# A decoder layer: projection stages of ScalarE and VectorE one place or step later, and another order at the change from self to cross attention

### What is the reference?

```python
x = x + self_attention(layernorm(x))                 # rotary q, k
    # qk = q.k ; dist2 = |q|^2 + |k|^2 - 2 qk
    # scores = scale * qk*qk / (dist2 + 1e-5), causal, softmax, @ v, @ Wo
x = x + cross_attention(layernorm(x), ctx, ctx)      # band of +-64 keys, softmax, @ v, @ Wo + bo
x = x + ffn(layernorm(x))                            # gated; activations rounded to 16 bits with a global
                                                     # maximum each, weights to 4 bits in blocks of 32
```

### Which lines change?

In the self jobs the high part (its copy and its square) moves from the place behind the squares to the end of the step, the middle part one place later into the next step and the low part one step later. In the cross jobs the high part moves from the start of the step to the place behind the squares; in jobs that lie in cross attention the remainder, the middle part, the low part and the store come a half step (one unit) or more later. The normalisation is cut in two halves, put into two steps or units. The block scales of the weights are three stages in three units of cross attention instead of one in self step 30, and their use on GpSimd three units later. ScalarE copies the turned output of self attention (copy_onT) after the squares of the next step instead of at the end of its own. In the interleaved part ScalarE, GpSimd and SyncE lose their lag of one unit, and VectorE leaves out unit 1.

```diff
     def self_job(g, s):
         put("vector", s - 2, "a", "statistics", "self", g)
-        put("scalar", s - 2, "m", "deviations", "self", g)
-        put("vector", s - 2, "b", "normalise", "self", g)
+        put("scalar", s - 2, "b", "deviations", "self", g)
+        for half in range(2):
+            put("vector", s - 2 + half, "b", "normalise", "self", g, half)
...
-            put("scalar", s + 2 + 2 * n, "m", "high", "self", g, n)
+            put("scalar", s + 2 + 2 * n, "b", "high", "self", g, n)
             put("gpsimd", s + 3 + 2 * n, "a", "rest", g, n)
-            put("scalar", s + 3 + 2 * n, "b", "middle", "self", g, n)
-            put("gpsimd", s + 4 + 2 * n, "a", "low", "self", g, n)
+            put("scalar", s + 4 + 2 * n, "m", "middle", "self", g, n)
+            put("gpsimd", s + 5 + 2 * n, "a", "low", "self", g, n)
...
-        put("scalar", s + 6, "a", "high_norms", g)
+        put("scalar", s + 6, "b", "high_norms", g)
         put("vector", s + 6, "b", "split_norms", g)
-        put("scalar", s + 7, "m", "middle_norms", g)
+        put("scalar", s + 7, "b", "middle_norms", g)
...
+    def cross_part(kind, g, s, late):
+        put("scalar", s + late, "b" if late else "m", "high", kind, g, 0)
+        put("vector", s + 2 * late, "b", "remainder", kind, g)
+        put("scalar", s + 1 + 2 * late, "m", "middle", kind, g, 0)
+        put("gpsimd", s + 2 + late, "a", "low", kind, g, 0)
+        put("sync", s + 3 + late, "b", "store", kind, g)
     def ctx_job(g, s):
         late = 0.5 if s >= SELF_UNITS else 0
-        put("vector", s + late, "a", "add_v", g)
+        put("vector", s + late, "b" if late else "a", "add_v", g)
         put("tensor", s + 1, "b", "multiply", "ctx", g, 0)
-        put("scalar", s + 1 + late, "a", "high", "ctx", g, 0)
-        put("vector", s + 1 + late, "b", "remainder", "ctx", g)
-        put("scalar", s + 2 + late, "m", "middle", "ctx", g, 0)
-        put("gpsimd", s + 3, "a", "low", "ctx", g, 0)
-        put("sync", s + 4, "b", "store", "ctx", g)
+        cross_part("ctx", g, s + 1, late)
     def xq_job(g, s):
-        put("vector", s - 2, "a", "statistics", "xq", g)
-        put("scalar", s - 2, "m", "deviations", "xq", g)
-        put("vector", s - 2, "b", "normalise", "xq", g)
+        put("vector", s - 2, "b" if late else "a", "statistics", "xq", g)
+        put("scalar", s - 2 + 2 * late, "b", "deviations", "xq", g)
+        for half in range(2):
+            put("vector", s - 2 + 2 * late + half * (1 - late), "b", "normalise", "xq", g, half)
...
-        put("vector", s + late, "a", "copy_xT", "xq", g)
+        put("vector", s + late, "b" if late else "a", "copy_xT", "xq", g)
...
-    put("vector", 30, "a", "weight_steps")
-    put("gpsimd", 48, "b", "dequantise")
+    for i in range(3):
+        put("vector", 47.5 + i / 2, "b", "weight_steps", i)
+    put("gpsimd", 49.5, "b", "dequantise")
...
+DRAIN = {
+    "tensor": (0, 1, 2, 3, 4, 5, 6),
+    "scalar": (0, 1, 2, 3, 4, 5, 6),
+    "vector": (0, 2, 3, 4, 5, 6, 7),
+    "gpsimd": (0, 1, 2, 3, 4, 5, 6),
+    "sync": (0, 1, 2, 3, 4, 5, 6),
+}
...
-            behind = 0 if engine == "tensor" else 1
...
-                if behind <= c < behind + 7:
-                    self_step(SELF_UNITS + c - behind, lambda place: None)
+                if c in DRAIN[engine]:
+                    self_step(SELF_UNITS + DRAIN[engine].index(c), lambda place: None)
                 cross_step(c, lambda place: taken("cross", c, place))
...
             taken("a")
             logarithm(u)
             squares(u)
+            copy_onT(u - 6)
             taken("m")
             reciprocals(u)
             exps(u - 3)
             copy_o(u - 4)
             taken("b")
-            copy_onT(u - 5)
```

More of the change, by code:

```diff
@@ L92, in ctx_job @@
         put("tensor", s, "b", "values", "ctx", g)
-        put("vector", s + late, "a", "add_v", g)
+        put("vector", s + late, "b" if late else "a", "add_v", g)
         put("tensor", s + 1, "b", "multiply", "ctx", g, 0)
-        put("scalar", s + 1 + late, "a", "high", "ctx", g, 0)
-        put("vector", s + 1 + late, "b", "remainder", "ctx", g)
-        put("scalar", s + 2 + late, "m", "middle", "ctx", g, 0)
-        put("gpsimd", s + 3, "a", "low", "ctx", g, 0)
-        put("sync", s + 4, "b", "store", "ctx", g)
+        cross_part("ctx", g, s + 1, late)
     def xq_job(g, s):
         late = 0.5 if s >= SELF_UNITS else 0
-        put("vector", s - 2, "a", "statistics", "xq", g)
-        put("scalar", s - 2, "m", "deviations", "xq", g)
-        put("vector", s - 2, "b", "normalise", "xq", g)
+        put("vector", s - 2, "b" if late else "a", "statistics", "xq", g)
+        put("scalar", s - 2 + 2 * late, "b", "deviations", "xq", g)
+        for half in range(2):
+            put("vector", s - 2 + 2 * late + half * (1 - late), "b", "normalise", "xq", g, half)
         put("gpsimd", s, "b", "bias_x", g)
         put("tensor", s, "b", "turn", "xq", g)
-        put("vector", s + late, "a", "copy_xT", "xq", g)
+        put("vector", s + late, "b" if late else "a", "copy_xT", "xq", g)
         put("tensor", s + 1, "b", "multiply", "xq", g, 0)
[L110 to L114, removed]
+        cross_part("xq", g, s + 1, late)
     put("tensor", 0, "b", "norms", 1)
@@ L144 @@
 FIRST = {
-    "vector": (("zero_keys",), ("statistics", "self", 0), ("scale",), ("normalise", "self", 0), ("statistics", "self", 1), ("normalise", "self", 1),
+    "vector": (("zero_keys",), ("statistics", "self", 0), ("scale",), ("normalise", "self", 0, 0), ("normalise", "self", 0, 1), ("statistics", "self", 1),
+               ("normalise", "self", 1, 0), ("normalise", "self", 1, 1),
                ("value_ones",), ("rotate", 0, 0), ("rotate", 0, 1), ("rotate", 0, 2), ("rotate", 0, 3), ("split_norms", 0), ("join_norms", 0),
@@ L424, in statistics, with normalise @@
             last.then_inc(aggr_done, 1)
[L426 to L430, removed]
+        def normalise(K, g, half):
+            if half == 0:
+                dve.wait_ge(rstd_done, norm_of(K, g) + 1)
+                if K == "xq":
+                    dve.wait_ge(xT_ready["self"], g + 1)
+            for b in range(2 * half, 2 * half + 2):
                 last = dve.tensor_scalar(xn[:, g * GB + b, :], t["x"][:, g * GB + b, :], meanvar[:, b, 0:1], rstd[:, b:b + 1],
                                          ALU.subtract, ALU.mult)
-            last.then_inc(xn_done, 1)
+            if half == 1:
+                last.then_inc(xn_done, 1)
         def rotate(g, i):
@@ L490, in join_norms @@
                                      op1=ALU.add).then_inc(npart_done, 1)
-        return dict(scale=lambda: t["scale"](dve), make_band=lambda: t["make_band"](dve), zero_keys=lambda: t["zero_keys"](dve), value_ones=lambda: t["value_ones"](dve), weight_steps=lambda: t["weight_steps"](dve), statistics=statistics, normalise=normalise,
+        return dict(scale=lambda: t["scale"](dve), make_band=lambda: t["make_band"](dve), zero_keys=lambda: t["zero_keys"](dve), value_ones=lambda: t["value_ones"](dve), weight_steps=lambda i: t["weight_steps"](dve, i), statistics=statistics, normalise=normalise,
                     rotate=rotate, copy_xT=copy_xT, copy_v=copy_v, remainder=remainder, add_v=add_v, split_norms=split_norms, join_norms=join_norms)
@@ L675, in value_ones, with weight_steps @@
             dve.memset(t["v_self"][HALF * e:HALF * (e + 1), :, :, :, 16 * e + HD:16 * e + HD + 1], 1.0).then_inc(t["v_set"], 1)
[L677 to L684, removed]
+    def weight_steps(dve, i):
+        if i == 0:
+            dve.wait_ge(t["ffn_loaded"], 48)
+            dve.tensor_reduce(wabs[:, :], blocks, AX.X, ALU.max, apply_absolute_value=True).then_inc(deq, 1)
+        if i == 1:
+            dve.wait_ge(deq, 1)
+            dve.tensor_scalar(wscale[:, :], wabs[:, :], 1.0 / 7.0, 1e-12, ALU.mult, ALU.max).then_inc(deq, 1)
+        if i == 2:
+            dve.wait_ge(deq, 2)
+            dve.reciprocal(winv[:, :], wscale[:, :]).then_inc(deq, 1)
     def dequantise(pool):
```

### What did one profiled run look like?

The page is one execution under the profiler, slowest core; times in us unless marked ns, Lnnn a source line. Parts: engine busy times, 40 slices in busy tenths (PEclk is TensorE's granted clock), DMA queues, the critical chain, the costliest instruction groups (busy, mean ns, idle before and its releaser), DMA issues.

```text
span 405.5 us, 9287 instructions
## 1 busy us (share of the span) xinstructions
PE 310.6 (77%) x3371; PEld 207.5 (51%) x3371; DVE 298.9 (74%) x649; ACT 250.0 (62%) x466; POOL 172.0 (42%) x175
## 2 busy tenths in 40 slices
PE   0856787797777787978579987899999869964067
PEld 0422555575555665656455664576767534321067
DVE  5754877975658958568368877789788757999972
ACT  1236878877586888584337655676776655858050
POOL 9134868875696888876002023191111200400000
PEclk9978589778898898686899998999999969989559
DMA  7446674375228385534023534252321000000003
GB/s 228 139 106 183 166 184 116 106 175 140 78 67 217 92 206 148 134 78 131 1 65 94 143 100 123 60 148 71 118 65 55 2 0 0 0 0 1 0 2 103
DMA packets 48845, 38.97 MB, mean 96 GB/s; under 512 B 36992, under 2 KB 41984, under 8 KB 48800
## 3 DMA queue, kind: packets, MB, share of 16 engines
q1 hardware_dynamic: 48800, 38.38, 35.3%
HBM read 28.15 MB, written 10.22 MB: 95 GB/s over the span
## 4 chain that ended last, share of the span: by engine, by line
PE 45%; DVE 25%; issue 11%; ACT 10%; POOL 6%; DMA 2%; ACTq 0%; DVEq 0%; SPq 0%; POOLq 0%
PE banks L1142 7%; PE banks L518 5%; PE banks L1154 4%; PE banks L826 4%; PE banks L1449 4%; PE banks L810 3%; PE banks L1462 3%; DVE F_part L1503 3%; PE banks L1125 3%; PE banks L1128 3%; DVE h L431 3%; DVE C_rowmax L1287 2%; PE banks L843 2%; POOL S_score L947 2%; ACT S_recip L903 2%
## 5 line engine op out<-in xcount | busy, mean ns | idle before, releaser
L947 POOL TENSOR_TENSOR S_score<-S_score,S_recip 128x768 f32<-128x768 f32 x32 | 58.2, 1819 | 24.6 <-ACT S_recip L903 24.0
L957 POOL TENSOR_SCALAR_AFFINE_SELECT S_score<-S_score 64x512 f32<-64x512 f32 x64 | 43.2, 675 | 6.8 <-POOL S_score L947 0.2
L1287 DVE TENSOR_REDUCE C_rowmax<-banks 128x4 f32<-128x512 f32 x64 | 43.8, 685 | 3.1 <-PE banks L1128 1.5
L1142 PE MATMUL banks<-early,S_recip 128*128 128x128 f32 x256 | 42.8, 291 | 2.6 <-DVE S_recip L1296 2.6
L810 PE MATMUL banks<-S_krows,S_qrows 78*64 78x128 bf16 x768 | 33.8, 249 | 14.3 <-ACT S_score L896 11.5
L1201 ACT ACTIVATE S_recip<-banks,C_rowmax 128x128 f32<-128x128 f32 x64 | 23.6, 369 | 33.9 <-DVE S_recip L1296 33.9
L1209 ACT ACTIVATE C_probT<-banks 128x512 f32<-128x512 f32 x64 | 38.1, 595 | 9.4 <-PE banks L1142 8.5
L810 PEld LDWEIGHTS banks<-S_krows,S_qrows 78*64 78x64 bf16 x768 | 28.4, 129 | 23.2 <-issue 10.8
L1449 PE MATMUL banks<-F_hT,wT 128*128 128x512 f32 x72 | 35.4, 650 | 2.9 <-DVE F_hT L1550 2.2
L1142 PEld LDWEIGHTS banks<-early,S_recip 128*128 128x128 f32 x256 | 27.4, 143 | 16.2 <-issue 10.5
L1296 DVE TENSOR_TENSOR S_recip<-C_rowmax,banks 128x384 f32<-128x384 f32 x64 | 35.0, 548 | 0.9
(11 more groups left out here) (155 smaller groups left out, 679.8 us busy)
## 6 DMA issues: line engine op xcount, KB each, us to landing
S_krows<-rows_self SPq DMA_DIRECT2D x32, 288.0 KB
S_qrows<-rows_self SPq DMA_DIRECT2D x16, 288.0 KB
S_qrows<-rows_cross SPq DMA_DIRECT2D x16, 288.0 KB
S_krows<-rows_cross SPq DMA_DIRECT2D x16, 288.0 KB
rows_self<-P_self_part SPq DMA_DIRECT2D x32, 128.0 KB, 2.7
rows_cross<-P_cross_part SPq DMA_DIRECT2D x32, 128.0 KB, 3.6
x_sb<-in_x SPq DMA_DIRECT2D x4, 256.0 KB, 6.3
context<-in_ctxT SPq DMA_DIRECT2D x4, 256.0 KB, 4.6
```

What stands on the lines that cost most here:

```text
L947: pool.tensor_tensor(s, s, recip[:, n % 2, :, :, :], ALU.mult).then_inc(mul_done, 1)
L957: pool.affine_select(out=part, in_=part, compare_op=ALU.is_ge, fill=MASKED, base=0, pattern=[[0, 2 * PAIRS], [-1, HALF]], channel_multipli ...
L1142: last = nc.tensor.transpose(p_t[n % 2][:, j, :], shifted[n % SHIFTS][:, j, :], t["ident"][:, :])
L1287: dve.tensor_reduce(rowmax[n % 2][:, :], p_s[n % 2][:, :, :], AX.X, ALU.max).then_inc(max_done, 1)
```

### How fast was the old version?

| what | value |
|---|---|
| median of 3 runs | 406.24 us (404.42 to 406.25) |
| profiled execution: its own time, its span | 407.36 us, 405.5 us |
| busy over the span: TensorE, VectorE, ScalarE, GpSimd | 310.6, 298.9, 250.0, 172.0 us |
| busy in 100 to 150 us (self attention): same order | 39.04, 35.29, 38.74, 39.27 of 50 us |
| busy in 200 to 250 us (cross attention): same order | 43.27, 37.34, 27.72, 7.60 of 50 us |
| busy in 250 to 300 us (cross attention): same order | 48.87, 40.71, 35.22, 16.80 of 50 us |
| mean granted TensorE clock | 0.874 of full speed |

### What was expected?

The bound was taken to be the order in which each engine waits, no single busy engine. Gains of 4, 3, 4 and 2.5 us sum to 13.5, less some 40% leaves 8: 398 us, 390 to 406 with 8 chances in 10.

### Faster or slower?

The kernel now needs 3.6% less time.

The changed kernel takes 392.88 us in the median of its four runs (fastest 391.08), the kernel before 405.78 us in the median of four; beside the experiments the latter took 406.55 us (13 runs) and 407.35 us (7 runs). The ratio on record is 0.964, 95% interval 0.9585 to 0.9695: faster by 3.6%; the two medians alone would give 0.968. The forecast was 398 us in 390 to 406. The profiled execution of the changed kernel took 393.35 us with a span of 391.5 us (before 407.36 and 405.5).

What follows compares the result with a forecast made beforehand.

Steps and rivals of the forecast that it cites:

- three kinds of waits on ScalarE: Mostly self attention: ScalarE's waits for rotation, projections and turned output, put behind ready work, give about 4, 3 and 4 us.
- the wait for the rotation: ScalarE waited 22.8 us in total; two or three waits now behind ready reciprocal and exponential give about 4 us.
- the waits for the projections: ScalarE waited 9.9 us in total; four in self attention, ending later than the scores, give about 3 us.
- the copy of the turned output: ScalarE waited 9.6 us for the turned output; half, 4 us, should go, as scores are written just before the transpose.
- The transition, 2.5 us: ScalarE idles 2.57 and 3.56 us before the first cross shifts while exponentials queue behind them; 2.5 us counted as gain.
- The next wait takes back some 40%: With VectorE, GpSimd and TensorE each above 70% busy, other waits take some 40% of 13.5 us, leaving 8 us.
- Cross attention hides most of what moves: After the transition TensorE is nearly full and hides most of what moves.
- late stages were the way to 410 us: Cross attention: delayed stages reach TensorE and row stores late; four jobs at 2 us each end at 410 us.
- The sum: Self attention and transition terms total 13.5 us; some 40% taken back leaves 8 us, hence 398 us.

### Why was the prediction right, and where its sum was not?

The kernel went from 405.78 to 392.88 us, a ratio of 0.964 on record (0.968 from the two medians). The main cause is the order of work within ScalarE, as forecast, at two spots. In self attention, stages that wait for another engine went behind work that was ready: of two kernels that differ in these places alone (the new order at the transition and in cross attention in both, the normalisation whole in both) the one with the old places had a ratio of 0.9767 to the kernel before, the one with the new places 0.9572, some 8 us (5.6 to 7.3 us between single runs of equal granted clock). At the transition, self attention's last exponentials no longer queue behind cross attention's first shifts: with the old lag of one unit behind TensorE put back, the kernel took 399.06 us, and the stretch from self attention's last logarithm to the fourth cross exponential went from 20.17 back to 25.04 us. Later places in cross attention brought some 3.5 us more, and cutting the normalisation in two halves took some 3 us of self attention's gain back, the latter at the edge of the noise.

- **Self attention: three kinds of waits on ScalarE, 4 + 3 + 4 = 11 us before anything is taken back.** The mechanism was right. From 39 to 178 us the wait for the rotation fell from 8.0 to 2.3 us, the waits for the projections (5.9 us) and the turned output (6.3 us) to nothing. Their worth without the split normalisation was about 8 us, not 11. The stages were moved back as a group, so no single share is shown but one: with the copy of the turned output alone put back, which the forecast put at 4 us, the kernel took 394.78 us, not clear of the changed kernel's 392.88. Of the 6.7 us of wait that came back before the copy, 3.8 us went from before the logarithm.
- **The transition, 2.5 us.** Right in kind, half in size: 5.0 us. The forecast counted, in part, the 2.57 and 3.56 us that ScalarE idles ahead of the two shifts. What counted is the chain: each self exponential that stood in line held up its values on TensorE, and the next pair of transposes behind them. In the kernel before the transposes of the last but one were done by 191.6 us and its exponential began at 193.48 us. The Trainium skill's page "PSUM — Partial Sum Buffer", section "Engine vs sequencer instructions", says that the queues of ScalarE, VectorE and GpSimd are strictly first in, first out; by that rule a ready exponential cannot pass a waiting shift, and this trace agrees, with 1.9 us between the two.
- **The next wait takes back some 40%, 5.5 us of 13.5.** This is the step that failed. It was drawn from how busy the other engines are, and no stretch bears the share out: at the transition nothing was taken back, and in self attention 4.4 to 5.7 us were left of 11. Part of what was lost there was one edit of the change itself, which the forecast named only as a danger in cross attention: the second half of the normalisation stands a step later, behind that step's maxima and shift on VectorE, and TensorE waits 12.5 us for it in four waits before it turns the input. With the normalisation whole the kernel took 390.11 us, so about 3 us were taken back beside the new ScalarE places, by intervals that overlap; beside the old ones the split cost some 10 us (ratio 1.0004 against 0.9767), clear of the noise.
- **Cross attention hides most of what moves; nothing was counted there, and late stages were the way to 410 us.** Wrong in sign: 3.6 us were gained. (Four jobs at 2 us each would, besides, only have cancelled the forecast gain of 8 us and ended at 406 us.) TensorE was taken as full, but early in cross attention it was not: it worked 43.27 of the 50 us from 200 to 250 us in the kernel before. With the old places alone put back the kernel took 396.30 us, at the same granted clock of 1.00 from 197 to 255 us: there VectorE stood 8.0 us at the head of a unit waiting for a stage of a projection (3.7, 2.2 and 2.1 us) and ScalarE 4.0 us, with the unit's score maximum and the shift by it behind them. At the later places these waits are gone.
- **The sum.** With the 40% spread evenly, the forecast is 6.6 us in self attention, 1.5 us at the transition and nothing in cross attention. The profiled executions gave 4.4, 5.0 and 3.6 us, and 1.0 us behind them, where nothing was changed. So self attention was put some 2 us too high and the other two 7 us too low. The direction was right by the mechanism. That 392.88 us lay in the range is in part luck: two errors partly cancelled, and the range reached 8 us to either side of 398.

What stays open: why the split normalisation costs some three times as much beside the old ScalarE places as beside the new, and whether the copy of the turned output gains anything once the normalisation is whole. Neither was tried.

The Trainium skill's page "Perfetto Trace Analysis", section "Optimization Strategy", advises to find the gaps on an engine and what ends them. The runs here agree that such gaps are worth time, and add a limit: 9.9 us less waiting on TensorE for the normalisation gave about 3 us.

### What carries over to other kernels?

In a static pipeline over several engines, put a stage that waits for another engine behind all work of the step that is ready, and put the producer of something that the next step needs as early as its own inputs allow; splitting a producer so that its second half lands one step later can cost more than the short hold-up it avoids. Where two loops are interleaved at their border, look for the draining loop's ready work standing behind the new loop's first waits. Mark a few starts in the timelines and compare stretch by stretch: parts that seem to add up in the total can be a gain and a loss in the same stretch. Compare stretches that no edit touches as well, since they show how much a stretch varies by itself.

### What did the runs show of the hardware?

The granted clock of TensorE was low behind one of the long waits in self attention. In the changed kernel TensorE idled 4.89 us before it turned an input at 83.88 us; from 83.8 to 91.8 us the mean granted clock was 0.61 of 2.4 GHz, hence mostly at the lower level of 1.2 GHz, and a step's 24 score matmuls took 1.49 us at 87.63 us, against 0.86 us in a step at 171.50 us. With the normalisation whole the idle time before the same input was 2.56 us (it was turned at 81.30 us), and the clock was no higher, 0.56 from 83.8 to 91.8 us. From 39 to 178 us it was 0.85 with the normalisation whole and 0.84 with the split. So the clock is not what set the two apart. The stretch in the changed kernel (start:end length, busy time and count of each engine, granted clock, DMA share, GB/s):

```profile
83.80:91.80 8.00, 7.92 (x93) 5.79 (x93) 4.21 (x11) 3.31 (x5) 3.12 (x3) 0.61 0.21 57
```
